# An attention and mixture-of-experts block on eight cores: one expert load issued earlier, one product in split fp32r, more fillers at the start, another order in the cross attention

**Profile.** The page is one execution under the profiler, slowest core; times in us unless marked ns, Lnnn a source line. Parts: engine busy times, 40 slices in busy tenths (PEclk is TensorE's granted clock), DMA queues, the critical chain, the costliest instruction groups (busy, mean ns, idle before and its releaser), DMA issues.

```text
span 186.0 us, 3367 instructions; the slowest of 8 cores (177.5 to 186.0 us)
## 1 busy us (share of the span) xinstructions
PE 170.4 (92%) x1196; PEld 149.1 (80%) x1196; DVE 116.8 (63%) x268; ACT 98.9 (53%) x269; POOL 90.3 (49%) x83
## 2 busy tenths in 40 slices
PE   7399999999999999999979999898995899999990
PEld 7288988899997777767866777687994899999970
DVE  0116866446697765452417664976891989999774
ACT  4016667499886933343144142635863767776251
POOL 0044003155898458200039999942963879883000
PEclk9999999999999999999999999999999799999997
DMA  5899899999600000560789910021399980000001
GB/s 94 194 296 374 245 305 364 322 339 325 235 6 0 0 0 0 211 262 3 238 241 301 400 34 2 7 74 59 86 269 221 365 352 2 0 4 0 0 5 56
DMA packets 9297, 29.25 MB, mean 157 GB/s; under 512 B 2112, under 2 KB 3904, under 8 KB 7744
## 3 DMA queue, kind: packets, MB, share of 16 engines
q1 hardware_dynamic: 9280, 29.03, 48.5%
HBM read 28.69 MB, written 0.33 MB: 156 GB/s over the span
## 4 chain that ended last, share of the span: by engine, by line
PE 86%; DVE 6%; DMA 4%; issue 2%; ACT 1%; SPq 0%; DVEq 0%
PE bank L493 17%; PE bank L495 16%; PE bank L494 16%; PE bank L557 8%; PE bank L593 7%; PE bank L511 5%; DMA Wq<-in_Wq 4%; PE bank L763 3%; PE bank L568 2%; PE bank L772 1%; PE bank L670 1%; PE bank L659 1%; PE bank L715 1%; DVE x L1139 1%; PE bank L739 1%
## 5 line engine op out<-in xcount | busy, mean ns | idle before, releaser
L493 PE MATMUL bank<-yT_r,w_hi 128*128 128x256 f32 x64 | 19.3, 301 | 2.7 <-issue 2.7
L494 PE MATMUL bank<-yT_r,w_hi 128*128 128x256 f32 x64 | 18.6, 291 | 0.0
L495 PE MATMUL bank<-yT_r,w_lo 128*128 128x256 f32 x64 | 18.6, 291 | 0.0
L486 POOL TENSOR_TENSOR w_lo<-qp,w_hi 128x512 fp32r<-128x512 f32 (+1 forms) x12 | 14.3, 1204 | 8.5 <-ACT w_hi L1083 8.5
L421 POOL TENSOR_TENSOR x_lo<-x_all,x_hi 128x512 fp32r<-128x512 f32 x8 | 10.3, 1287 | 14.1 <-ACT x_hi L923 14.1
L493 PEld LDWEIGHTS bank<-yT_r,w_hi 128*128 128x128 f32 x64 | 12.9, 201 | 3.7 <-issue 3.6
L557 PE MATMUL bank<-xT,qp 128*128 128x128 f32 x128 | 15.7, 276 | 0.0
L436 POOL TENSOR_TENSOR probs<-probs,share 128x512 f32<-128x512 f32 x8 | 8.3, 1040 | 14.5 <-DVE share L1184 14.5
L557 PEld LDWEIGHTS bank<-xT,qp 128*128 128x128 f32 x128 | 15.0, 192 | 0.3 <-issue 0.2
L1164 DVE SCALAR_TENSOR_TENSOR QT_lo<-bank,bq,QT_hi 128x256 fp32r<-128x256 f32 x16 | 7.0, 479 | 12.4 <-ACT QT_hi L938 12.4
L938 ACT ACTIVATE QT_hi<-bank,bq 128x256 fp32r<-128x256 f32 x16 | 6.7, 471 | 13.6 <-PE bank L511 10.0
(11 more groups left out here) (226 smaller groups left out, 569.7 us busy)
## 6 DMA issues: line engine op xcount, KB each, us to landing
qp<-in_expert_w SPq DMA_DIRECT2D x4, 1024.0 KB, 13.3
Wq<-in_expert_scale SPq DMA_DIRECT2D x8, 320.0 KB, 13.1
Wq<-in_Wq SPq DMA_DIRECT2D x8, 256.0 KB, 7.9
xT<-in_xT SPq DMA_DIRECT2D x4, 512.0 KB, 15.8
x_all<-in_x SPq DMA_DIRECT2D x4, 512.0 KB, 16.4
Wo<-in_Wo SPq DMA_DIRECT2D x1, 2048.0 KB, 13.2
ctxT<-in_ctxT SPq DMA_DIRECT2D x1, 2048.0 KB, 18.6
ctx_all<-in_ctx SPq DMA_DIRECT2D x1, 2048.0 KB, 9.8
```

Of the source, the lines that this page charges most:

```text
L486: pool.tensor_tensor(w_lo[f % SPLITS][:, first:last], w[:, first:last], w_hi[f % SPLITS][:, first:last], ALU.subtract).then_inc(w_lo_pool, 1)
L493: pe.matmul(out, w_parts[0], x_parts[0], start=start, stop=False)
L494: pe.matmul(out, w_parts[0], x_parts[1], start=False, stop=False)
L495: return pe.matmul(out, w_parts[1], x_parts[0], start=False, stop=stop)
```

**Starting point.**

| what | value |
|---|---|
| time before, median of 3 | 186.64 us (186.4 to 188.66) |
| profiled execution, its own time | 187.86 us |
| its span on the slowest core (core 3) | 186.0 us |
| spans of cores 0 to 7 | 181.4, 179.0, 178.4, 186.0, 182.7, 180.9, 177.5, 184.3 us |
| TensorE busy (PE) | 170.4 us, 92% |
| VectorE, ScalarE, GpSimd busy | 116.8, 98.9, 90.3 us |
| chain that ended last | PE 86%, DVE 6%, DMA 4%, issue 2%, ACT 1% |

**Computes.**

```python
# x: 16 x 128 x 256, ctx the same; 16 query heads, 4 key/value heads, width 128; fp32
Q = x @ Wq + bq;  K = x @ Wk + bk;  V = x @ Wv + bv
attn = softmax(Q @ K.T / sqrt(128))           # per sequence and head
x = layernorm(x + (attn @ V) @ Wo + bo)
# cross attention: the scores are summed over the batch and masked, A = max(|sum|, 1)
O = A @ (ctx @ Wh);  Y = groupnorm(O) * gamma + beta
x = layernorm(x + relu(x @ wg_w) * Y @ wo_w)
# 64 routed experts, top 6, in 8 groups (f = 0..7); a shared expert
for f in range(8):
    xe = x + w @ muW.T;  gate, up, down with low-rank parts
    y += expert_f(xe) * share_f
x = layernorm(x + y + shared(x))
```

**Modification.** Seven edits in one. The reload of slot 0 (group 4) is issued right behind the masks' loads, that of slot 1 (group 5) behind the spread weights of group 3. `values` of tile 1 becomes three fp32r products: ScalarE now writes the hi part of y of tile 1, VectorE the lo part, ScalarE and GpSimd split Wv. In units 5 to 7 ScalarE takes over the copy that VectorE made of the turned probabilities, and `out_project` of the parts 0 and 1 goes ahead of `mix`. There are 16 fillers instead of 8 ahead of the first query projection. In the cross attention the gates of tile 1 and the beta product of tile 1 are cut in halves and placed in waits, one filler goes away, and the last normalisation of tile 0 comes ahead of the statistics of tile 1.

```diff
+            sp.wait_ge(first_split, 2)
+            load_expert(SLOTS)
             soft_dram = ...
             for f in range(F):
                 ...
+                if f == HALF_E - 1:
+                    sp.wait_ge(first_split, 4)
+                    load_expert(SLOTS + 1)
-            for f in range(SLOTS, F):
-                if f - SLOTS < 2:
-                    sp.wait_ge(first_split, 2 * (f - SLOTS) + 2)
-                else:
...
+            for f in range(SLOTS + 2, F):
...
-            keep_busy(bank[7], 8, warm)
+            keep_busy(bank[7], 16, warm)
...
 def mix(u):
+                    if b - PAIR >= BT:
+                        pe.wait_ge(y_lo_out, b - PAIR - BT + 1)
 def values(n):
+                if n == KV:
+                    pe.wait_ge(y_lo_out, BT)
+                    pe.wait_ge(wv_lo_ready, DK)
...
+                    if i:
+                        mm = product(o_bank[n % 2][:, :], parts(Wv_hi[k], Wv_lo[k], j * DH, DH),
+                                     (yT1_hi[k][:, heads], yT1_lo[k][:, heads]), k == 0, k == DK - 1)
...
                 if part >= 0:
                     values(part)
+                if 1 <= part < KV - 1:
+                    out_project(part - 1)
                 mix(u)
-                if part >= 1:
+                if part == KV - 1:
                     out_project(part - 1)
...
-            gates(1)
-            keep_busy(o2_bank[0], 1)
+            gates(1, (0,))
...
             mm.then_inc(at_sum, 1)
+            gates(1, (1,))
...
             residual_out(1)
+            beta_out(1, (0,))
...
                 if i:
-                    beta_out(i)
+                    beta_out(i, (1,))
 # ScalarE, for u in range(UNITS)
+                if u > UNITS // 2:
+                    act.wait_ge(pt_ready, u + 1)
+                    act.activation(PT_hi[u % 2][:, :], turn_bank[:, :], ACT.Copy).then_inc(pt_hi_ready, 1)
...
 # VectorE
+            def take_mixed(u):
+                if u == UNITS // 2:
+                    dve.wait_ge(score_ready, UNITS)
+                for b in range(PAIR * u, PAIR * (u + 1)):
+                    dve.wait_ge(y_out, b + 1)
+                    for k in range(DK):
+                        ins = dve.tensor_tensor(of_batch(yT1_lo[k], b), mixed(b, k), of_batch(yT1_hi[k], b), ALU.subtract)
+                    ins.then_inc(y_lo_out, 1)
             def take_turned(u):
+                if u > UNITS // 2:
+                    take_mixed(u - 1)
+                else:
...
             for i in range(TILES):
                 dve.wait_ge(out_ready, i + 1)
                 statistics(1, 2 * TILES, i, out_bank[i][:, 0:D])
-            for i in range(TILES):
                 normalise(1, 2 * TILES, i, tile(x2, i), out_bank[i][:, 0:D]).then_inc(x_ready, 1)
```

More of the change, by code:

```diff
@@ L124, in program @@
         with ExitStack() as once:
-            Wo_hi = []
+            Wo_hi, q_second = [], []
             for k in range(DK):
                 Wo_hi.append(place(once, f"Wo_hi{k}", H * D // 2, F32R))
-                place(once, f"q_second{k}", H * D // 2)
+                q_second.append(place(once, f"q_second{k}", H * D // 2, F32R)[:, :])
         qp = sb("qp", DK * H * TOK)
@@ L145, in program @@
         cross_w, route_w = sb("cross_w", XCOLS), sb("route_w", RCOLS)
+        with ExitStack() as once:
+            xoT_r = place(once, "xoT_r", DK * TOK, F32R)
         xoT, xo = sb("xoT", DK * TOK), sb("xo", TILES * D)
-        x1, x2, x2T = sb("x1", TILES * D), sb("x2", TILES * D), sb("x2T", DK * TOK)
+        x1 = sb("x1", TILES * D)
+        with ExitStack() as once:
+            x2_r, x2T_r = place(once, "x2_r", TILES * D, F32R), place(once, "x2T_r", DK * TOK, F32R)
+        x2, x2T = sb("x2", TILES * D), sb("x2T", DK * TOK)
+        yT1_hi, yT1_lo = [Wq_lo[:, k * H * P:(k + 1) * H * P] for k in range(DK)], [xT_r[:, 0:H * P], q_second[0]]
+        Wv_hi, Wv_lo = [xoT_r, x2_r], [x2T_r, WkT_hi[:, 0:KV * DH]]
         bq, bv, bo = sb("bq", H), sb("bv", KV), sb("bo", D)
@@ L230, in program @@
         pt_lo_ready = sem("pt_lo_ready")
-        y_ready, y_out = sem("y_ready"), sem("y_out")
+        y_ready, y_out, y_lo_out = sem("y_ready"), sem("y_out"), sem("y_lo_out")
+        wv_hi_ready, wv_lo_ready = sem("wv_hi_ready"), sem("wv_lo_ready")
         o_ready, o_out, wo_done, acc_ready, xb_ready = (
@@ L301, in proj_dst, with of_batch, mixed @@
             return of_k[:, head:head + 2], proj_bank[n % 8][:, :].rearrange("p (h b s) -> p h b s", h=2, b=B)
+        def of_batch(t, b):
+            return t.rearrange("p (h t) -> p h t", h=H)[:, :, b % BT * OWN:(b % BT + 1) * OWN]
+        def mixed(b, k):
+            return mix_bank[b % PAIR][:, k * D:(k + 1) * D].rearrange("p (h s) -> p h s", h=H)
         def mix_dst(b):
@@ L396, in _ @@
                                  .to_broadcast([F, R, TOK])).then_inc(spread_in[f], 16)
-            for f in range(SLOTS, F):
-                if f - SLOTS < 2:
-                    sp.wait_ge(first_split, 2 * (f - SLOTS) + 2)
-                else:
-                    sp.wait_ge(w_lo_dve, f - SLOTS - 1)
-                    sp.wait_ge(w_lo_pool, (f - SLOTS - 1) * 3)
+                if f == HALF_E - 1:
+                    sp.wait_ge(first_split, 4)
+                    load_expert(SLOTS + 1)
+            for f in range(SLOTS + 2, F):
+                sp.wait_ge(w_lo_dve, f - SLOTS - 1)
+                sp.wait_ge(w_lo_pool, (f - SLOTS - 1) * 3)
                 load_expert(f)
@@ L442, in _ @@
                 out_weights_hi(n)
+            for k in range(DK):
+                pool.wait_ge(wv_hi_ready, k + 1)
+                pool.tensor_tensor(Wv_lo[k][:, :], Wv[:, k * KV * DH:(k + 1) * KV * DH], Wv_hi[k][:, :], ALU.subtract
+                                   ).then_inc(wv_lo_ready, 1)
             pool.wait_ge(own_in, 32)
@@ L592, in values @@
                     at = (k * H + j * G) * P
-                    mm = pe.matmul(o_bank[n % 2][:, :], Wv[:, k * KV * DH + j * DH:k * KV * DH + (j + 1) * DH],
-                                   yT[i][:, at:at + G * P], start=k == 0, stop=k == DK - 1)
+                    heads = slice(j * G * P, (j + 1) * G * P)
+                    if i:
+                        mm = product(o_bank[n % 2][:, :], parts(Wv_hi[k], Wv_lo[k], j * DH, DH),
+                                     (yT1_hi[k][:, heads], yT1_lo[k][:, heads]), k == 0, k == DK - 1)
+                    else:
+                        mm = pe.matmul(o_bank[n % 2][:, :], Wv[:, k * KV * DH + j * DH:k * KV * DH + (j + 1) * DH],
+                                       yT[0][:, at:at + G * P], start=k == 0, stop=k == DK - 1)
                 mm.then_inc(o_ready, 1)
@@ L663, in cross_scores, with gates @@
                     mm.then_inc(xscore_ready, 1)
-            def gates(i):
-                for n in range(DK):
+            def gates(i, blocks=range(DK)):
+                for n in blocks:
                     for k in range(DK):
@@ L671, in gates @@
                                        x1T[:, k * TOK + i * P:k * TOK + (i + 1) * P], start=k == 0, stop=k == DK - 1)
-                mm.then_inc(gate_ready, 1)
+                if blocks[-1] == DK - 1:
+                    mm.then_inc(gate_ready, 1)
             for n in range(KV, PARTS):
@@ L696, in _, with beta_out @@
             mm.then_inc(at_sum, 1)
+            gates(1, (1,))
             def residual_out(i):
                 pe.matmul(out_bank[i][:, 0:D], ident[:, :], tile(x1, i), start=True, stop=False)
-            def beta_out(i):
+            def beta_out(i, blocks=range(DK)):
                 pe.wait_ge(beta_gates, i + 1)
-                for k in range(DK):
+                for k in blocks:
                     pe.matmul(out_bank[i][:, 0:D], of_tile(gate_beta, i)[:, k], cross_w[:, WO_AT + k * D:WO_AT + (k + 1) * D],
@@ L964, in take_mixed, with value_weights_hi @@
                     for k in range(DK):
-                        ins = act.activation(dst[:, k], src[:, k], ACT.Copy)
+                        ins = act.activation(of_batch(yT1_hi[k], b) if b >= BT else dst[:, k], src[:, k], ACT.Copy)
                     ins.then_inc(y_out, 1)
+            def value_weights_hi(k):
+                act.activation(Wv_hi[k][:, :], Wv[:, k * KV * DH:(k + 1) * KV * DH], ACT.Copy).then_inc(wv_hi_ready, 1)
             def values_hi(n):
@@ L984, in _ @@
                     take_mixed(u - 1)
+                if u > UNITS // 2:
+                    act.wait_ge(pt_ready, u + 1)
+                    act.activation(PT_hi[u % 2][:, :], turn_bank[:, :], ACT.Copy).then_inc(pt_hi_ready, 1)
                 if u + 2 < UNITS:
                     exps(u + 2)
+                else:
+                    value_weights_hi(u + 2 - UNITS)
                 if u == 1:
@@ L1184, in shares_of @@
                 dve.reciprocal(share[u % 2][:, :], mass[u % 2][:, :]).then_inc(share_ready, 1)
-            def take_turned(u):
[L1187 to L1190, removed]
+            def take_mixed(u):
```

(13 more changed lines are left out.)

**After the run.** Run time went down by 3.7%.

The changed kernel takes 180.87 us (179.6 to 180.93, 4 runs) where the kernel before, run beside it again, takes 187.04 us (186.4 to 188.66, 4 runs); the ratio is 0.9626, 95% interval 0.9543 to 0.9709.

The account below looks back on a forecast made before the run. TensorE's own work and its few waits or slow spells were taken as the bound. Terms 4.1 + 2.5 + 1.0 + 0.8 = 8.4 us off core 3, counted as 7.6 us, gave 179.0 us, range 175.5 to 183.0.

Parts of the forecast that it names:

- The load's wait and the clock behind it: Before group 4 in the experts' part: issuing its weights earlier removes 2.7 us of TensorE idling and 1.4 us of low clock.
- The warm start: First query projection: 16 fillers let TensorE arrive warm where Wq is late, about 2.5 us off the slowest cores.
- The values in fp32r: Values of tile 1: six fp32r products save 1.4 us over four times, less 0.4 us for VectorE's lo parts: 1.0 us.
- The cross order: Cross attention: half a beta product, one filler and an earlier normalisation save about 0.8 us.

**Why the prediction held in time and missed in its parts.**

The forecast was 179.0 us, 175.5 to 183.0, and faster; the measured 180.87 us lies in that range, 1.9 us above its likeliest case. Of the 7.6 us that it counted, 6.2 us came (187.04 less 180.87). The main cause is the order of one DMA queue: the weights of the fifth expert group, group 4, are no longer issued behind the routing's stores, and TensorE no longer stands still for them. With these loads moved and nothing else, the kernel before took 182.58 and 181.33 us beside a median of 185.09 us; with them put back, the changed kernel lost all of its gain, 186.06 us beside 186.22 us for the kernel before.

The terms were added up for core 3, the slowest of the profiled execution before. There 8.4 us were counted, and 7.5 us came (186.0 to 178.5 us): the two large terms brought 4.3 and 2.9 us, somewhat more than forecast, the two small ones less. That both large terms lay on one core was the chance of that execution, and the forecast took them for the kernel's.

- **The load's wait and the clock behind it, 4.1 us off the slowest core.** The mechanism held: the wait is gone, and the experts' part fell from 60.4 to 56.1 us on core 3, 4.3 us. The clock was part of it: after 4.05 us of standing still, with the fillers added alone, the granted clock was 0.50 for over 6 us, while with the loads moved it stayed at 1.00 through a window with the DMA engines busy for 0.99 of the time. The Trainium skill, page "TensorE: Matmul & The Clock Gate", section "HAM oscillation — how this bites in real kernels", describes such a wait for a DMA, with the matmuls behind it running cold. The trace with 0.50 behind 4.05 us agrees; but core 0 of the kernel before stood 2.6 us and kept 1.00, so not every such wait was followed by a low clock. What the step is worth to the kernel's time depends on the other edits: alone it brought some 3 us, and taking it out of the changed kernel costs 5.2 us (186.06 less 180.87, measured on two chips).
- **The warm start, 2.5 us off the slowest cores.** With 16 fillers instead of 8 (products that only keep TensorE busy), the first projection was to run at full rate also where its weights, Wq, land late. On core 3 that came: the 32 records took 6.91 instead of 9.76 us, and the scores began at 31.3 instead of 34.2 us. The step that failed is the sum, in which the kernel's time was to lose these 2.5 us whatever came behind. With 16 fillers alone the scores of every core began by 31.2 us, and yet the kernel took 186.83 us: the cores waited longer for group 4 (up to 5.2 instead of 3.9 us for ScalarE), and the granted clock was 0.50 for some 7 us on three cores, where it had been so for some 3 us on three cores. Whether that is because cores in step ask for their weights at the same time was not tried. With the loads moved, the fillers are worth what one late core costs: without them the slowest core ended at 179.5 to 183.8 us in four executions, with them at 179.4 to 180.7 us in five. In the changed kernel the same step was smaller, from 177.9 to 180.4 us with 8 fillers to 177.8 to 179.1 us with 16. The mistake was to read the gain from one execution, in which the two slowest cores happened to be those with late Wq; over 106 core spans of the kernel before, the median was 181.8 us and nine tenths lay at or below 184.0 us, and fillers alone moved these to 182.4 and 184.5 us.
- **The values in fp32r, 1.0 us.** They gave 0.66 us, read from the first score to the first product with ctx on cores that did not wait for Wo. The step from one of these products of tile 1 to the next, with the output product between, fell as forecast by some 0.3 us, from 3.15 to 2.82 us, and there are four of them. But the first of the four now waits for the lo part of the last sequences, which VectorE makes last. On core 0 of the changed kernel the chain shows that wait just ahead of the first fp32r product, and VectorE's timeline what ended it, the last lo part, done at 73.13 us:

```profile
67.97 1.72 PE bank L625 x4
...
72.88 0.35 issue
73.23 0.47 PE bank L515
```

```profile
72.72 0.41 DVE L1237 TENSOR_TENSOR q_second<-bank,Wq_lo 128x256 fp32r<-128x256 f32 x1
```

The wait of 0.35 us and a first record of 0.47 instead of 0.23 us make 0.6 us, where the forecast had left 0.4 us.

- **The cross order, 0.8 us.** It gave 0.3 us. The removed filler and the halved products came off, but the earlier normalisation of tile 0 delays tile 1's statistics on VectorE, and tile 1's normalisation is what the end waits for: it began 6.46 instead of 6.59 us after the statistics of the group normalisation.
- **What the sum left out.** Wo, the weights of the output product, lands late on some cores. In GpSimd's program a part of Wo comes ahead of the probabilities that TensorE wants next, so they wait with it. On core 4 of the changed kernel, its slowest, GpSimd's timeline shows it:

```profile
48.01 0.61 POOL L446 CAST Wo_hi<-Wo 128x512 fp32r<-128x512 f32 x1 [3.35 <-DMA Wo<-in_Wo]
48.58 1.04 POOL L454 TENSOR_TENSOR probs<-probs,share 128x512 f32<-128x512 f32 x1
```

TensorE waits 1.3 us for these probabilities, and that core is the one that ends last, at 179.1 us. From its first score to its first product with ctx it takes 64.96 us, where five other cores take 63.4 to 63.5 us; in this execution that accounts for the 1.4 us by which the slowest core stayed above the median of 177.7 us. In the kernel before, one core's GpSimd waited 0.5 us for Wo and TensorE on none. Why Wo lands later now was not tried.

**What to carry to other kernels.**

Find what each load is truly waiting for, and look in the order of its queue for what stands ahead of it: a load whose slot is free should not be issued behind stores that wait for something else. Price a stall of TensorE by the wait and by the clock behind it. Do not add gains that were read on the slowest core of one execution: take the waits of all cores, and ask of each gain whether the next wait, untouched, will swallow it.

**What the runs showed of the hardware that was not expected.**

How long TensorE stands does not by itself tell whether its clock falls. In the kernel before, core 5 stood 2.3 us in front of group 4 and was then granted 0.50, while core 0 stood 2.6 us and kept 1.00; with the fillers alone, two cores that both stood 2.6 us had the low clock for some 3 and some 7 us. So cores of one execution part behind waits that are nearly equal. Windows behind the wait in the kernel before, first core 5, then core 0 (from and to, length, then busy us of TensorE, its weight load, VectorE, ScalarE and GpSimd with the number of records; granted clock, share of the DMA engines, GB/s):

```profile
140.00:144.00 4.00, 4.00 (x22) 4.00 (x23) 3.47 (x10) 2.95 (x7) 3.11 (x4) 0.59 1.01 398
```

```profile
140.00:144.00 4.00, 3.21 (x25) 2.97 (x26) 3.82 (x9) 2.59 (x8) 3.12 (x4) 1.00 0.98 334
```

The granted clock is 0.59 in the one window and 1.00 in the other.
